# Asking for row fetches earlier, and regrouping small matmuls, in a vision tower with routed experts

## What was changed

- The row `br` is stored five times (`NT * E`) in `rows`, and one matmul writes it for all five tiles, issued ahead of the last `down` tile of the MLP; before there was one such matmul for each tile.
- The ranks take six matmuls, with wide moving operands, in place of twenty; `onehotb` has one more plane.
- The first up bias is moved: three of its four slots go ahead of the wait for `onehot_ready`, the fourth behind `number(3)`.
- Five matmuls of 128x256 whose result nobody reads (`keep_busy`): one before the last transposes, one before the ranks, three behind them.
- `permb` has five buffers, not two. The first four asks compare with `row` and run one after the other; their numbers come in gather (0, 1) and behind it (2, 3). Asks 4 to 7 follow the counts, and their numbers come together behind the up of round 1.
- POOL issues fetches 0 to 3 when tokens are told, and 4 to 7, each if its round is used, ahead of all stores.
- The copies of the gathered rows are done by ACT, not DVE.

```diff
@@ -170,7 +170,7 @@
...
         mine = sb("mine", [P, NR * P], BF16)
-        rows = sb("rows", [P, 5 * D + E])
+        rows = sb("rows", [P, 5 * D + NT * E])
         cols = sb("cols", [P, 4 * KT + FT])
...
@@ -200,7 +200,10 @@
...
         perm = scr[:, 0:NT * P].rearrange("p (i n) -> p i n", i=NT)
-        permb = scr[:, NT * P:2 * NT * P].bitcast(BF16).rearrange("p (b i n) -> p b i n", b=2, i=NT)
+        AW = NT * P // 2
+        spots = [scr[:, NT * P + b * AW:NT * P + (b + 1) * AW] for b in range(2)]
+        spots += [nT[:, :, :].rearrange("p k n -> p (k n)")[:, b * AW:(b + 1) * AW] for b in range(3)]
+        permb = [a.bitcast(BF16).rearrange("p (i n) -> p i n", i=NT) for a in spots]
...
@@ -212,7 +215,7 @@
...
         onehot = sb("onehot", [P, NT, E])
-        onehotb = sb("onehotb", [P, NT, E], BF16)
+        onehotb = sb("onehotb", [P, NT + 1, E], BF16)
         beforeb = sb("beforeb", [P, P], BF16)
...
@@ -365,7 +368,7 @@
...
             sp.dma_start(cols[:, :], cols_d).then_inc(const_in, 16)
-            sp.dma_start(rows[:, :], rows_d.broadcast_to((P, 5 * D + E))).then_inc(rows_in, 16)
+            sp.dma_start(rows[:, :], rows_d.broadcast_to((P, 5 * D + NT * E))).then_inc(rows_in, 16)
             sp.dma_start(wqkv[:, :, :], wqkv_d).then_inc(wqkv_in, 16)
...
@@ -662,6 +665,10 @@
...
                     pe.wait_ge(nT_ready[1], NT)
+                if i == NT - 1:
+                    pe.wait_ge(rows_in, 16)
+                    pe.matmul(bank[3][:, 0:NT * E], cst("ones")[0:1, :], rows[0:1, 5 * D:],
+                              start=True, stop=False, skip_group_check=True)
                 for j in range(FT):
...
@@ -670,38 +677,57 @@
...
                 t0, n = TILES[i]
-                if i == 0:
-                    pe.wait_ge(rows_in, 16)
-                pe.matmul(bank[3][0:n, i * E:(i + 1) * E], cst("ones")[0:1, 0:n], rows[0:1, 5 * D:],
-                          start=True, stop=False)
                 pe.wait_ge(nT_ready[2], i + 1)
...
                     last = pe.matmul(bank[3][0:n, i * E:(i + 1) * E], nT[:, k, t0:t0 + n], wr[:, k, :],
-                                     start=False, stop=(k == KT - 1))
+                                     start=False, stop=(k == KT - 1), skip_group_check=True)
                 return last
+
+            def keep_busy(n):
+                for _ in range(n):
+                    pe.matmul(bank[7][:, 0:2 * P], ident, const[:, 0:2 * P], start=True, stop=True)
...
             for i in range(1, NT):
+                if i == NT - 1:
+                    keep_busy(1)
                 transpose_tile(2, i)
...
+            def up_bias(r, lo=0, hi=GP):
+                for s in range(lo, hi):
+                    if r:
+                        pe.wait_ge(eh_ready[s], r)
+                    for g in range(GP):
+                        pe.matmul(bank[s][g * SL:(g + 1) * SL, 0:FG], mine[:, r * P + s * SL:r * P + (s + 1) * SL],
+                                  biasb[:, g * FG:(g + 1) * FG], start=True, stop=False)
+
+            pe.wait_ge(mine_ready, 1)
+            pe.wait_ge(bias_split, 3)
+            up_bias(0, 0, GP - 1)
+
+            keep_busy(1)
             pe.wait_ge(onehot_ready, 1)
             pe.wait_ge(bf_ready, 3)
-            for i in range(NT + 1):
-                for j in range(min(i + 1, NT)):
-                    last = pe.matmul(bank[4][:, i * E:(i + 1) * E], beforeb[:, :] if j == i else onesb[:, :],
-                                     onehotb[:, j, :], start=(j == 0), stop=(j == min(i, NT - 1)))
+            pe.matmul(bank[4][:, 0:(NT + 1) * E], beforeb[:, :], onehotb[:, :, :].rearrange("p i e -> p (i e)"),
+                      start=True, stop=False, skip_group_check=True)
+            for j in range(NT):
+                later = NT - j
+                last = pe.matmul(bank[4][:, (j + 1) * E:(NT + 1) * E].rearrange("p (i e) -> p i e", e=E), onesb[:, :],
+                                 onehotb[:, j:j + 1, :].broadcast_to((P, later, E)),
+                                 start=False, stop=(j == NT - 1), skip_group_check=True)
             last.then_inc(rank_mm, 1)
+            keep_busy(3)
...
                 pe.wait_ge(permb_ready, q + 1)
-                dst = bank[5 if q == 0 else 7][:, 2 * P + q:2 * P + q + 1]
+                dst = bank[5 if q < RF else 7][:, 2 * P + q:2 * P + q + 1]
                 for i, (t0, n) in enumerate(TILES):
                     for c in range(2):
-                        last = pe.matmul(dst, permb[0:n, q % 2, i, :], tokb[0:n, i, c:c + 1],
+                        last = pe.matmul(dst, permb[q % len(permb)][0:n, i, :], tokb[0:n, i, c:c + 1],
                                          start=(i == c == 0), stop=(i == NT - 1 and c == 1))
...
@@ -715,6 +741,7 @@
...
                         number(0)
+                        number(1)
...
@@ -723,14 +750,6 @@
...
                 last.then_inc(turn_mm, 1)
-
-            def up_bias(r):
-                for s in range(GP):
-                    if r:
-                        pe.wait_ge(eh_ready[s], r)
-                    for g in range(GP):
-                        pe.matmul(bank[s][g * SL:(g + 1) * SL, 0:FG], mine[:, r * P + s * SL:r * P + (s + 1) * SL],
-                                  biasb[:, g * FG:(g + 1) * FG], start=True, stop=False)
...
@@ -765,33 +784,29 @@
...
             gather()
-            pe.wait_ge(mine_ready, 1)
-            pe.wait_ge(bias_split, 3)
-            up_bias(0)
+            pe.wait_ge(tid_ready, 1)
+            number(2)
+            number(3)
+            up_bias(0, GP - 1)
             pe.wait_ge(gather_ready, KT)
             up(0)
-            number(1)
-            number(2)
             turn(1)
...
             up(1)
-            number(3)
-            number(4)
             n_rounds = rounds_in_use(pe)
+            for q in range(4, NR):
+                number(q)
             turn(2)
...
             up(2)
-            number(5)
-            number(6)
             turn(3)
...
             up(3)
-            number(7)
             for r in range(RF, NR):
...
@@ -1006,9 +1021,9 @@
...
             def ask(q, where):
-                if q >= 2:
-                    v.wait_ge(tid_mm, q - 1)
-                v.scalar_tensor_tensor(out=permb[:, q % 2, :, :],
+                if q >= len(permb):
+                    v.wait_ge(tid_mm, q - len(permb) + 1)
+                v.scalar_tensor_tensor(out=permb[q % len(permb)],
                                        in0=where[:, :].rearrange("p (i o) -> p i o", o=1).broadcast_to((P, NT, P)),
...
@@ -1016,11 +1031,13 @@
...
                 v.wait_ge(tid_mm, hi)
-                v.tensor_copy(tidi[:, lo:hi], bank[5 if lo == 0 else 7][:, 2 * P + lo:2 * P + hi]).then_inc(tid_ready, 1)
+                v.tensor_copy(tidi[:, lo:hi], bank[5 if lo < RF else 7][:, 2 * P + lo:2 * P + hi]).then_inc(tid_ready, 1)
...
             place_rows(2, NT)
-            ask(0, row)
+            for q in range(RF):
+                ask(q, row)
+            told(0, 2)
...
@@ -1039,7 +1056,7 @@
...
             link(v.tensor_tensor(pos[:, :], seat[:, :], away[:, :], ALU.add))
-            told(0, 1)
+            told(2, 4)
             link(v.tensor_tensor(cnt[:, 2, :], cnt[:, 3, :], cnt[:, 1, :], ALU.add))
...
@@ -1050,14 +1067,11 @@
...
                 .then_inc(meta_ready, 1)
-            for k in range(KT):
-                v.wait_ge(gather_mm, k + 1)
-                v.tensor_copy(xeT[:, 0, k, :], bank[6 + k][:, 0:P]).then_inc(gather_ready, 1)
             v.tensor_scalar(mine[:, RF * P:NR * P].rearrange("p (s n) -> p s n", n=SL),
...
                             cst("part"), None, ALU.is_equal).then_inc(slot_ready, 1)
-            ask(1, pos)
-            ask(2, pos)
+            ask(4, pos)
+            ask(5, pos)
             n_rounds = rounds_in_use(v)
...
@@ -1092,20 +1106,14 @@
...
             turn_hidden(0)
-            told(1, 3)
-            ask(3, pos)
-            ask(4, pos)
+            ask(6, pos)
+            ask(7, pos)
             turn_hidden(1)
-            told(3, 5)
-            ask(5, pos)
-            ask(6, pos)
+            told(4, NR)
             finish(0)
             turn_hidden(2)
-            told(5, 7)
-            ask(7, pos)
             finish(1)
             turn_hidden(3)
-            told(7, 8)
             finish(2)
...
@@ -1213,6 +1221,9 @@
...
+            for k in range(KT):
+                a.wait_ge(gather_mm, k + 1)
+                a.activation(xeT[:, 0, k, :], bank[6 + k][:, 0:P], ACT.Copy).then_inc(gather_ready, 1)
             hidden(0)
...
@@ -1296,12 +1307,13 @@
...
             fetch(0, 1)
+            fetch(1, 1)
+            fetch(2, 2)
+            fetch(3, 2)
             n_rounds = rounds_in_use(g)
-            fetch(1, 2)
-            fetch(2, 2)
-            fetch(3, 3)
-            with g.If(n_rounds > ASKED[4]):
-                fetch(4, 3)
+            for q in range(RF, NR):
+                with g.If(n_rounds > ASKED[q]):
```

(14 more changed lines are left out.)

## The computation

```python
h = tok(x, W)                                    # patches @ W
h = layernorm(h + attn(h, ...))                  # ln, qkv, rope, causal softmax, Wo, ln, gelu MLP
logits = h @ Wr + br
idx = argmax(logits, -1)
gates = softmax(logits)[idx]
for e in range(8):
    y = gelu(h @ W1[e] + b1[e]) @ W2[e] + b2[e]
    out += y * (gates * (idx == e))[:, None]
h = layernorm(h + out)
```

## Baseline

| | before |
|---|---|
| time, median of 3 runs | 202.77 us (202.3 to 202.84) |
| profiled execution, its own time | 200.35 us |
| its span | 198.4 us |
| PE busy | 164.3 us (83%) |
| DVE busy | 116.9 us (59%) |
| ACT busy | 52.8 us (27%) |
| POOL busy | 57.3 us (29%) |
| moved by DMA | 45.01 MB, mean 227 GB/s |
| chain that ended last | PE 54%, DVE 23%, DMA 11%, issue 5%, POOL 4%, ACT 1% |

### Profiler output for the unedited kernel

The page is one execution under the profiler, slowest core; times in us unless marked ns, Lnnn a source line. Parts: engine busy times, 40 slices in busy tenths (PEclk is TensorE's granted clock), DMA queues, the critical chain, the costliest instruction groups (busy, mean ns, idle before and its releaser), DMA issues.

```text
span 198.4 us, 4867 instructions
## 1 busy us (share of the span) xinstructions
PE 164.3 (83%) x1970; PEld 110.3 (56%) x1970; DVE 116.9 (59%) x343; ACT 52.8 (27%) x122; POOL 57.3 (29%) x86
## 2 busy tenths in 40 slices
PE   2999949857888859899999967998599999994920
PEld 1686525335666637677887656655255555562410
DVE  0038588986999877940268848656219355384150
ACT  2013314456445117745000270033003032130000
POOL 1020568892896387000000000213402120210101
PEclk9999999999999979999999975589669999999696
DMA  5999303206000099999999003008958999998000
GB/s 143 346 415 422 131 21 111 68 15 151 4 5 28 3 357 423 429 429 433 433 423 436 25 0 123 27 3 329 404 220 304 378 377 411 425 416 358 27 7 15
DMA packets 9451, 45.01 MB, mean 227 GB/s; under 512 B 1382, under 2 KB 4457, under 8 KB 6098
## 3 DMA queue, kind: packets, MB, share of 16 engines
q1 hardware_dynamic: 8850, 43.28, 55.8%
q0 software_dynamic: 576, 1.38, 2.4%
HBM read 42.88 MB, written 1.97 MB: 226 GB/s over the span
## 4 chain that ended last, share of the span: by engine, by line
PE 54%; DVE 23%; DMA 11%; issue 5%; POOL 4%; ACT 1%; SPq 0%; POOLq 0%; DVEq 0%
PE bank L762 11%; PE bank L666 9%; PE bank L744 8%; PE bank L655 6%; DMA expert_w<-we_in 5%; PE bank L475 4%; DMA scr<-token_rows,tidi 4%; DVE scr L874 3%; PE bank L713 3%; DVE expert_w L916 2%; DVE mx L915 2%; PE bank L615 2%; DVE expert_w L844 2%; DVE rinv L923 2%; PE bank L469 2%
## 5 line engine op out<-in xcount | busy, mean ns | idle before, releaser
L762 PE MATMUL bank<-expert_w,scr 128*32 128x256 f32 x384 | 27.0, 432 | 0.1
L744 PE MATMUL bank<-expert_w,scr 128*32 128x256 f32 x384 | 23.3, 398 | 0.0
L1294 POOL DMA_INDIRECT scr<-token_rows,tidi x6 | 6.6, 1108 | 57.5 <-DVE tidi L1019 56.5
L1209 ACT ACTIVATE scr<-bank 128x256 f32<-128x256 f32 x24 | 9.2, 384 | 41.6 <-PE bank L744 41.6
L762 PEld LDWEIGHTS bank<-expert_w,scr 128*32 128x32 f32 x384 | 13.8, 125 | 11.1 <-issue 4.7
L1309 POOL DMA_INDIRECT out<-res,eti x6 | 6.0, 1000 | 46.8 <-DVE res L1092 46.8
L475 PE MATMUL bank<-expert_w 128*128 128x256 f32 (+1 forms) x60 | 15.7, 418 | 3.9 <-DMA expert_w<-tokw_in 3.9
L1081 DVE SCALAR_TENSOR_TENSOR res<-bank,scr 128x256 f32<-128x256 f32 x6 | 2.9, 484 | 26.7 <-PE bank L762 26.7
L666 PE MATMUL bank<-w,scr 128*128 128x256 f32 (+1 forms) x80 | 17.6, 380 | 0.0
L744 PEld LDWEIGHTS bank<-expert_w,scr 128*32 128x32 f32 x384 | 12.0, 116 | 9.3 <-issue 1.7
L655 PE MATMUL bank<-nT,expert_w 128*128 128x256 f32 (+1 forms) x64 | 16.4, 409 | 0.0
(11 more groups left out here) (149 smaller groups left out, 277.5 us busy)
## 6 DMA issues: line engine op xcount, KB each, us to landing
expert_w<-we_in SPq DMA_DIRECT2D x8, 2048.0 KB, 19.7
expert_w<-we_in SPq DMA_DIRECT2D x16, 1024.0 KB, 9.7
expert_w<-xT_in SPq DMA_DIRECT2D x6, 288.0 KB, 4.6
expert_w<-w_in SPq DMA_DIRECT2D x1, 1024.0 KB, 10.9
w<-w_in SPq DMA_DIRECT2D x1, 1024.0 KB, 12.6
const<-consts_in SPq DMA_DIRECT2D x1, 832.0 KB, 6.3
expert_w<-tokw_in SPq DMA_DIRECT2D x6, 128.0 KB, 4.7
expert_w<-wqkv_in SPq DMA_DIRECT2D x1, 768.0 KB, 8.7
```

The lines of the kernel that those rows point to most:

```text
L744: last = pe.matmul(bank[s][g * SL:(g + 1) * SL, 0:FG], xeT[:, r % 2, k, s * SL:(s + 1) * SL], w1_of(e, g, k), start=False, stop=(k == KT - 1))
L762: last = pe.matmul(y[s * SL:(s + 1) * SL, 0:D], ehT[:, r % 2, s, j * SL:(j + 1) * SL], w2_of(place(r, s), j), start=False, stop=(j == FT - 1))
L1209: a.activation(eh[:, s, :], bank[s][:, 0:FG], ACT.Gelu).then_inc(eh_ready[s], 1)
```

## A guess before measuring

Behind the first expert round the kernel was taken as bound by the weight stream, and the stream by its gates. The terms summed as 202.8 - 8.3 - 0.5 - 0.7 = 193.3; forecast 193.2 us, range 190.0 to 197.0.

## Timing with the edit

Run time went down by 3.3%.

The changed kernel takes 195.06 us (194.75 to 196.08, 4 runs) against 202.56 us for the kernel before, measured beside it (202.3 to 202.84, 4 runs): a ratio of 0.967, 95% interval 0.961 to 0.973. Measured again later, it took 194.14 against 201.55 us, ratio 0.966 (0.956 to 0.976).

What follows compares the result with a forecast made beforehand.

Steps and rivals of the forecast that it cites:

- The row fetch issued beside the stream makes the wait, and it goes: Before round 2's turn: its row fetch, issued with the weight stream, takes 7.61 us to land; fetched earlier, the wait goes.
- The stream then has no gaps and takes 43 us, 8.3 us off: Spare weight stream, first issue to last down's start: without gaps it should take 43 us instead of 51.3, saving 8.3 us.
- Ahead of the stream, 0.5 us net: Before the weight stream: fewer matmuls save about 0.5 us, possible clock gain set against added numbers and asks; net 0.5 us.
- Four numbers and three more asks come in front: Before the weight stream: the added numbers and asks count against the savings there; no size of their own was given.
- The unread matmuls may keep the clock up: In gather (5.9 us at 0.50) and first up (5.00 us): unread matmuls may keep the clock up; no separate gain given.
- The last down waits less and gains 0.7 us: At the last down, 5.27 us against 3.45 for a later one: it waits less and may gain 0.7 us.
- Slower, if asks and unread matmuls hold up gather at half clock: Gather and first up delayed by over 3 us while fetches still queue behind the stream: about 205 us; chance 0.03.

## Review

### Why the prediction was right in sum and wrong in its terms

The prediction was 193.2 us, 9.6 us below the 202.8 us that it started from; measured were 195.06 us against 202.56, 7.5 us. The cause is made of two parts of like size. Row fetches that go out before the weight stream shorten the stream, from its first issue to its last landing, from 51.3 to 47.7 us (47.0 in a second profile). And PE (TensorE) has its full clock again when it reaches the gather of the first expert round and that round's up, its first matrix product, so that the way from the last logit matmul to the stream's first issue fell from 16.9 to 13.7 us. The new order of asks, numbers and fetches alone took 200.35 us against 201.55 us before, everything else alone 198.77 us, both together 194.14 us.

- *The row fetch issued beside the stream makes the wait, and it goes.* Right. Before, the fetch took 7.61 us to land and PE stood idle 2.8 us in front of the transposes that need its rows; after, the fetch went out 4.5 us ahead of the stream and the chain has no row fetch. With only the later fetches held back until the stream began, the landing took 7.02 us again, the down (second product) behind it 5.14 us in place of 3.45, the stream 49.9 us and the kernel 198.54 us, 3.2 us above the changed kernel with only its last numbers moved, measured with it (195.31).
- *The stream then has no gaps and takes 43 us, 8.3 us off.* This step failed, by its size: it fell by 3.6 us (4.3 in the second profile). All time above the 42 us that the bytes need at 0.42 MB/us was counted as gaps of the wait. Set against 421 GB/s, slice by slice, the kernel before loses 1.6 us at the start (the rate climbs for two slices), 5.0 us in the middle and 1.8 us at the end; after the change it loses 1.5, 1.6 and 2.5 us. Only the middle was the wait's: it lost 3.3 us with the fetches held back, and 3.8 us in the kernel without the new order. What is left of it, a hole 12 us behind the first issue, did not go when the last four numbers were moved behind the first down (48.0 us): it moved to the next gate.
- *Ahead of the stream, 0.5 us net.* Also mis-sized: 3.2 us. The clock was named as a possible gain, but its price, the 5.9 us of gather at the half clock and the first up of 5.00 us, was set off against the numbers and asks that come in front. The trace has gather's halves at 1.31 and 1.50 us after, 2.77 and 2.73 before, and the first up at 3.51 against 5.00: 4.2 us from the two. Step by step, the way was 16.9 us before and 19.0 with the new order alone; with the fewer and earlier small matmuls too it was 17.3, and with the five unread ones 13.7. So the fewer matmuls brought 1.7 us there, where 0.5 was forecast, and the unread ones 3.6.
- *Four numbers and three more asks come in front.* They cost 2.1 us where the clock was low (19.0 against 16.9), and nothing on balance where it was high in gather (13.2 to 13.8 us, against 13.4 without the new order). The numbers are hardly faster at the high clock, 0.83 us for two against 0.90. But there, without the new order, PE has to wait 1.28 us for DVE's copies before the first up, and with it the numbers fill that time and ACT does the copies; the copies alone were not tried. That is in part why the parts do not add: by the times the order alone brings 1.2 us, the rest alone 2.8, both 7.4; by the way and the stream in the traces 1.5, 4.2, and 6.8 to 7.4.
- *The unread matmuls may keep the clock up.* They do, and are worth more than was thought: without the five the changed kernel took 198.41 us against 194.14 measured with it (2.5 us between the two profiles whose dense parts have the same clock), and the clock was 0.50 through gather. In three of the five profiles that have them the clock still falls, in the profile after to 0.50 between 118 and 121 us, and is back for gather; in the other two it stays at 1.00 from the ranks to the first up. Where it falls, they run at the low clock, and the last three of them delay gather by some 0.8 us. The Trainium skill, page "TensorE: Matmul & The Clock Gate", part 1, says that the gate sets the clock by how busy PE has been recently. For the return of the clock the traces agree, with PE busy 1.53 us of 4 ahead of a low clock in gather and throughout the like stretch ahead of a full one. What makes it fall is not shown: in the kernel before it was low by the end of the logits, with PE busy until then.
- *The last down waits less and gains 0.7 us.* Wrong: it took 5.40 us (5.27 before), since PE still waits for the last pieces (3.1 and 1.3 us idle), and the clock is low there in both kernels (a mean of 0.72 after, 0.69 before).
- *Slower, if asks and unread matmuls hold up gather at half clock.* It did not happen as a whole; the 2.1 us that the new order costs at half clock are its smaller form.

The gain from the stream was put 4.7 us too high, that from the last down 0.8 us too high, and that ahead of the stream 2.7 us too low. The terms as the traces have them make 6.7 us; the times, which vary by some 2 us from run to run of a kernel, make 7.5. That the sum came within 1.9 us is in good part luck. How the fetch and the stream share the queues: the Trainium skill's page "DMA: Bandwidth & Descriptors", section on queues, rings and completion order, has each DMA engine take turns between its queue rows, a packet at a time. By that a fetch beside a full stream is slowed, but needn't outwait it; that agrees with 7.0 to 7.6 us where an undisturbed fetch landed in 3.0 and the pieces of the stream that are gated by the ups took 5.0 to 11.6.

Open: how long the end of the stream has to be. Its last 4 us ran at 279, 137 and 70 GB/s in one profile of the changed kernel and lost 2.5 us; a second profile of the same kernel (317, 93, 63) lost 1.6. No run altered the tail.

### What to carry to other kernels

Send the small transfers that PE will wait for ahead of a bulk stream, and price the gain from the stretch that their wait stretched: take off start and tail of the stream first, as they stay. Before work is put into a stretch, look at the clock granted there and at who waits: the same new order cost nothing on balance ahead of the stream at 2.4 GHz and 2.1 us at 1.2 GHz. Whether the clock came back before gather was decided by filling PE's short waits ahead of it. Two changes that each bring 1 to 3 us alone may bring 7 together, so a part that seems worthless alone (0.995) is to be tried with the clock restored.

### What the runs showed that was not expected

- Five matmuls whose result nobody reads were worth 2.5 to 4.3 us in a kernel of 195 us, though all five lie on the chain and take 4.0 us of it.
- A pair of profiles can mislead by a stretch of half clock elsewhere: the first 40 us ran at a granted clock of 0.96 in one profile of the changed kernel and 1.00 in another, its logits ending at 117.75 and 115.96 us, with spans of 193.0 and 191.2 us.
- 16.8 MB of weights in pieces of 1,024 KB never took under 46.3 us, with 1.5 us lost while the rate climbs and 2.5 us in the tail of the profile after.
